# Silu of four feed-forward tiles by Tanh and a product on VectorE, with new call lists

**Trace summary.** How to read it: one execution, slowest core, us unless ns; L and a number is a source line. 1 busy time by engine, 2 the same in 40 slices (tenths; PEclk the granted TensorE clock), 3 DMA queues, 4 the chain that set the end, 5 groups by cost and what they waited for, 6 DMA issues and landing times.

```text
span 203.8 us, 3179 instructions
## 1 busy us (share of the span) xinstructions
PE 163.1 (80%) x904; PEld 120.7 (59%) x908; DVE 178.1 (87%) x315; ACT 162.2 (80%) x295; POOL 100.5 (49%) x172
## 2 busy tenths in 40 slices
PE   6910059924999999999998999999999997870756
PEld 4700055804589858798774498866569664530544
DVE  1899999999999999999999999998667777986952
ACT  4870976997997068995988999999979989898630
POOL 3560589003209113599900073656246847778560
PEclk9995558995599999999999999999999999997578
DMA  4999600000600000000000000000200200324321
GB/s 114 365 387 396 238 2 2 3 0 2 206 0 3 0 0 2 5 2 0 2 4 1 0 0 0 5 0 0 47 12 0 51 0 10 68 31 116 64 77 51
DMA packets 12304, 11.55 MB, mean 57 GB/s; under 512 B 7680, under 2 KB 10368, under 8 KB 12032
## 3 DMA queue, kind: packets, MB, share of 16 engines
q1 hardware_dynamic: 11856, 11.33, 17.9%
q10 hardware_dynamic: 432, 0.03, 0.2%
HBM read 8.69 MB, written 1.05 MB: 48 GB/s over the span
## 4 chain that ended last, share of the span: by engine, by line
PE 60%; DVE 19%; issue 8%; ACT 7%; POOL 4%; POOLq 1%; DVEq 0%; ACTq 0%
PE banks L1659 55%; PE banks L1656 5%; DVE Fs L1209 4%; DVE Ys L1218 4%; DVE nd L1229 2%; DVE banks L1409 1%; DVE decay L1153 1%; DVE wn L1417 1%; DVE tn L1237 1%; POOL wn L568 1%; ACT banks L890 1%; ACT banks L886 1%; ACT wn L912 1%; POOL gap_r L438 1%; DVE dtp L1282 1%
## 5 line engine op out<-in xcount | busy, mean ns | idle before, releaser
L1659 PE MATMUL banks<-inw,uT 128*128 128x8 f32 (+1 forms) x64 | 20.4, 444 | 16.7 <-DVE uT L1256 16.7
L1659 PEld LDWEIGHTS banks<-inw,uT 128*128 128x128 f32 x64 | 11.2, 215 | 23.0 <-issue 22.6
L1209 DVE TENSOR_TENSOR_SCAN Fs<-D,E 128x514 f32<-128x514 f32 x16 | 21.0, 1334 | 0.6 <-POOL D L441 0.5
L1659 PE MATMUL banks<-uT,inw 128*128 128x256 f32 x80 | 20.2, 397 | 0.0
L1302 DVE SCALAR_TENSOR_TENSOR cv<-banks,cols,cv 128x255 f32<-128x255 f32 (+2 forms) x48 | 19.3, 470 | 0.0
L1218 DVE TENSOR_TENSOR_SCAN Ys<-D,Fs 128x514 f32<-128x514 f32 x16 | 18.9, 1203 | 0.0
L500 POOL TENSOR_TENSOR vs<-vv,grow 128x512 f32<-128x512 f32 x4 | 4.5, 1131 | 28.5 <-issue 18.3
L1659 PEld LDWEIGHTS banks<-uT,inw 128*128 128x128 f32 x80 | 15.2, 197 | 3.1 <-issue 1.4
L1659 PEld LDWEIGHTS banks<-vv,skips 128*128 128x128 f32 x128 | 15.2, 192 | 2.1 <-issue 2.0
L1659 PE MATMUL banks<-w2T,wn 128*128 128x256 f16 x64 | 10.4, 320 | 7.6 <-DMA wn<-wn 7.6
L1659 PE MATMUL banks<-b1b,diag 128*128 128x512 f32 x32 | 15.1, 595 | 0.6 <-POOL diag L474 0.6
(11 more groups left out here) (201 smaller groups left out, 478.0 us busy)
## 6 DMA issues: line engine op xcount, KB each, us to landing
wn<-in_w_dram SPq DMA_DIRECT2D x2, 1024.0 KB, 12.7
inw<-in_in_w_dram SPq DMA_DIRECT2D x1, 1160.0 KB, 9.3
vT<-in_kT_dram SPq DMA_DIRECT2D x4, 256.0 KB, 5.0
xcT<-in_xT_dram SPq DMA_DIRECT2D x4, 256.0 KB, 4.9
xn<-in_x_dram SPq DMA_DIRECT2D x4, 256.0 KB, 7.5
out_dram<-ot SPq DMA_DIRECT2D x8, 128.0 KB, 1.7
b1b<-in_b_dram SPq DMA_DIRECT2D x1, 512.0 KB, 6.1
outw<-in_out_w_dram SPq DMA_DIRECT2D x1, 512.0 KB, 12.3
```

Of the source, the lines that this page charges most:

```text
L1209: dve.tensor_tensor_scan(Fs[:, w, k], D[:, w, 0:CT * TS], E[:, b % 2, k].rearrange("p c t -> p (c t)"), 0.0, ALU.mult, ALU.add).then_inc(f ...
L1659: return pe.matmul(dst, lhsT, rhs, start=start, stop=stop)
```

**Starting point.**

| what | value |
|---|---|
| median of 3 runs | 205.1 us (204.43 to 205.75) |
| the profiled execution | 205.91 us, its span 203.8 us |
| TensorE busy | 163.1 us (80%) |
| VectorE busy | 178.1 us (87%) |
| ScalarE busy | 162.2 us (80%) |
| GpSimd busy | 100.5 us (49%) |
| table loads on ScalarE | 24 of 1283 ns |
| mean granted TensorE clock | 0.908 |
| the chain that ended last | PE 60%, DVE 19%, issue 8%, ACT 7%, POOL 4% |

**Computes.**

```python
def bitlinear158(x, w, b):
    xq = act_quant(rms_norm(x))          # rows rounded to 127 steps
    wq = weight_quant(w)                 # weights rounded to -1, 0, 1 times a scale
    return jnp.einsum('bsd,od->bso', xq, wq) + b

h = jax.nn.silu(bitlinear158(x, w1, b1))         # (rows, 1024)
h = jax.nn.gelu(h, approximate=False)
h = layer_norm(h, ln_g, ln_b)
return bitlinear158(h, w2, b2)                   # (rows, 256)
```

**Patch.** For tiles 4 to 7 Silu(a h) is no longer one activation. ScalarE writes Tanh of half the argument to SBUF, VectorE computes (tanh + 1) * h in PSUM, and Gelu reads that with the half scale folded in. The scale of these tiles (`al1`) is halved at its source, and the diagonal matrix of the bias is made with 0.5 in place of 1.0, so that the bias stays as it was. The buffer of Tanh is `own`, free by then. The lists of all five engines and the banks of PSUM (`HOME`) are new. ScalarE's list has 22 table loads where it had 24: the four behind `ffn_gelu(3)` are gone, and two more are in the part before `ffn_silu(0)`. One more `warm` (8 matmuls that nobody reads) stands ahead of the last turns, where it stood at the very end. The counts of the turns share the semaphore of `weight_columns`.

```diff
+        def ffn_half(i):
+            return own[:, i % 2, 0].rearrange("p a t -> p (a t)")
+        FIRST_TANH = 4
...
-                pool.tensor_scalar(diag[:, i % 2], ident[:], ral1[:, i:i + 1], 1.0, ALU.mult, ALU.mult).then_inc(dg_ok, 1)
+                pool.tensor_scalar(diag[:, i % 2], ident[:], ral1[:, i:i + 1], 1.0 if i < FIRST_TANH else 0.5, ALU.mult, ALU.mult).then_inc(dg_ok, 1)
...
             def ffn_silu(i):
                 act.wait_ge(h_ps, i + 1)
-                act.activation(ffn_mid(i), ffn_mid(i), ACT.Silu, scale=al1[:, i:i + 1]).then_inc(S_ok, 1)
+                if i < FIRST_TANH:
+                    act.activation(ffn_mid(i), ffn_mid(i), ACT.Silu, scale=al1[:, i:i + 1]).then_inc(S_ok, 1)
+                else:
+                    if i - FIRST_TANH >= 2:
+                        act.wait_ge(sg_ok, i - FIRST_TANH - 1)
+                    act.activation(ffn_half(i), ffn_mid(i), ACT.Tanh, scale=al1[:, i:i + 1]).then_inc(S_ok, 1)
 
             def ffn_gelu(i):
-                act.wait_ge(S_ok, i + 1)
-                act.activation(ffn_mid(i), ffn_mid(i), ACT.Gelu, accum_out=gsum[:, i:i + 1]).then_inc(G_ok, 1)
+                if i < FIRST_TANH:
+                    act.wait_ge(S_ok, i + 1)
+                    act.activation(ffn_mid(i), ffn_mid(i), ACT.Gelu, accum_out=gsum[:, i:i + 1]).then_inc(G_ok, 1)
+                else:
+                    act.wait_ge(sg_ok, i - FIRST_TANH + 1)
+                    act.activation(ffn_mid(i), ffn_mid(i), ACT.Gelu, scale=al1[:, i:i + 1], accum_out=gsum[:, i:i + 1])\
+                        .then_inc(G_ok, 1)
...
+                dve.tensor_scalar(whalf[:], wmean[:, 0:1], 0.5, None, ALU.mult).then_inc(wmean_ok, 1)
...
+            def ffn_gate(i):
+                dve.wait_ge(S_ok, i + 1)
+                dve.scalar_tensor_tensor(ffn_mid(i), ffn_half(i), 1.0, ffn_mid(i), ALU.add, ALU.mult).then_inc(sg_ok, 1)
...
# ScalarE's list, its end
             turned_y(3, 0)
-            square_y(3, 1)
-            act.preload_act_table_set("silu_and_others")
             ffn_silu(4)
             ffn_square(3)
+            turned_y(3, 1)
             gate_h(3)
-            turned_y(3, 1)
             square_h(3)
+            ffn_gelu(4)
             ffn_silu(5)
-            act.preload_act_table_set("gelu_and_others")
-            ffn_gelu(4)
             gate_h(4)
+            square_h(4)
+            ffn_var(4)
             turned_q1(3)
-            ffn_var(4)
-            square_h(4)
             ffn_gelu(5)
             ffn_var(5)
+            ffn_silu(6)
+            turned_q1(4)
             ffn_square(4)
-            turned_q1(4)
-            act.preload_act_table_set("silu_and_others")
-            ffn_silu(6)
             ffn_square(5)
+            ffn_gelu(6)
             ffn_silu(7)
-            act.preload_act_table_set("gelu_and_others")
-            ffn_gelu(6)
             ffn_var(6)
...
# VectorE's list, near its end (new)
             ffn_shift(3)
+            ffn_gate(4)
...
+            ffn_gate(5)
+            ffn_out(0)
...
             ffn_shift(5)
+            ffn_gate(6)
             ffn_max(4)
...
             ffn_scale(5)
+            ffn_gate(7)
```

More of the change, by code:

```diff
@@ L30 @@
 HOME = {
-    "warm": (6, 2, 1, 5, 0, 4, 4, 3, 3, 6),
+    "warm": (4, 2, 1, 3, 5, 0, 4, 1, 2, 6),
     "cond_sum": 1,
     "weight_sums": 7,
[L34 to L50, removed]
+    "features": (7, 1, 6, 5),
+    "conv_in": ((3, 2), (6, 3), (4, 1), (6, 0)),
+    "conv_turns": ((2, 3), (7, 2), (1, 0), (7, 6)),
+    "gate_in": ((5, 1), (3, 5), (6, 4), (4, 5)),
+    "r2_turns": (0, 4, 7, 7),
+    "scores": (6, 0, 5, 4),
+    "log_decays": (((0, 0), (5, 2)), ((6, 3), (5, 7)), ((6, 0), (0, 4)), ((7, 5), (2, 3))),
+    "running_sums": (4, 1, 2, 5),
+    "within": ((0, 2), (3, 5), (1, 4), (5, 6)),
+    "between": (5, 2, 0, 2),
+    "y_turns": ((5, 2), (1, 0), (2, 7), (2, 3)),
+    "project": (1, 1, 0, 7, 6),
+    "q1_turns": (0, 3, 3, 2, 2),
+    "ffn_up": (2, 6, 2, 0, 4, 0, 6, 2),
+    "weight_columns": 1,
+    "ffn_turns": ((0, 0), (0, 0), (0, 0), (0, 0), (0, 0), (0, 0), (6, 7), (2, 3)),
+    "ffn_down": (7, 3, 4, 5, 0, 1, 4, 5),
 }
@@ L355, in _ @@
             load_xT(0)
+            load_k(1)
+            load_outw()
+            load_x(2)
             load_x(1)
+            load_w2()
+            load_xT(3)
+            load_b1()
+            load_inw()
+            load_xT(1)
             load_xT(2)
-            load_k(1)
-            load_x(2)
+            load_b2()
+            load_k(3)
             load_k(2)
[L361 to L364, removed]
+            load_x(0)
             load_w1()
[L366 to L372, removed]
             load_lng()
             load_lnb()
+            spread_sums(0)
             spread_sums(1)
             spread_sums(2)
+            turn_q2(0)
             spread_sums(3)
-            turn_q2(0)
+            load_x(3)
             turn_q2(1)
+            turn_q2(3)
+            store(0)
             turn_q2(2)
[L381 to L384, removed]
             turn_q2(4)
             turn_q2(5)
+            store(1)
             store(3)
+            store(2)
             store(4)
@@ L608, in _ @@
             ffn_dev(1)
-            norm_y(2, 0)
-            residual_bias(1)
             ffn_diag(2)
             ffn_rms(0)
+            residual_bias(1)
+            ffn_diag(3)
+            ffn_rms(1)
+            ffn_round(0)
             norm_y(2, 1)
-            ffn_rms(1)
-            ffn_diag(3)
+            ffn_dev(2)
             second_ratio(3)
-            ffn_round(0)
-            ffn_dev(2)
+            residual_bias(2)
+            ffn_round(1)
+            norm_h(2)
             state_values(3)
-            norm_h(2)
             quantise_h(2)
             ffn_diag(4)
+            ffn_dev(3)
+            norm_y(3, 0)
+            norm_y(3, 1)
             ffn_rms(2)
[L624 to L627, removed]
             ffn_diag(5)
-            norm_y(3, 1)
             ffn_rms(3)
@@ L945, in _ @@
             make_turn(1)
-            wkv_own(2)
+            act.preload_act_table_set("exp_and_others")
+            gate_x(1)
+            weight_abs(0)
+            wkv_exp(2)
             features(0)
+            weight_abs(1)
+            act.preload_act_table_set("natural_log_exp_and_others")
             softplus_log(0)
-            make_skips()
-            weight_abs(1)
             ratio2(0)
             conv_last_tap(0, 1)
+            exp_a()
             conv_last_tap(0, 0)
+            wkv_own(2)
@@ L954, in _ @@
+            make_D(2)
+            make_turn(2)
+            running_sums(0)
+            recip_seed(1, 0, 2)
+            make_skips()
+            act.wait_ge(wabs_ok, 2)
+            decays(0, 0, 0)
             act.preload_act_table_set("silu_and_others")
             silu_z(0, 0)
[L956 to L962, removed]
@@ L963, in _ @@
-            wkv_own(3)
-            decays(0, 0, 0)
-            make_turn(2)
-            act.preload_act_table_set("silu_and_others")
-            silu_z(0, 1)
-            gate_x(2)
             silu_conv(0, 0)
             silu_conv(0, 1)
-            act.preload_act_table_set("natural_log_exp_and_others")
+            silu_z(0, 1)
+            cross_scores(0)
+            act.preload_act_table_set("exp_and_others")
             decays(0, 0, 1)
-            conv_last_tap(1, 1)
+            decays(0, 1, 0)
@@ L974, in _ @@
+            growths(0)
             wkv_exp(3)
-            growths(0)
-            decays(0, 1, 0)
             features(1)
             decays(0, 1, 1)
+            conv_last_tap(1, 1)
+            gate_x(2)
+            wkv_own(3)
+            square_y(0, 0)
+            act.preload_act_table_set("natural_log_exp_and_others")
             softplus_log(1)
+            turned_y(0, 0)
             conv_last_tap(1, 0)
-            square_y(0, 0)
+            square_y(0, 1)
             make_turn(3)
@@ L995, in _ @@
+            decays(1, 0, 0)
             gate_h(0)
-            act.preload_act_table_set("natural_log_exp_and_others")
-            decays(1, 0, 0)
+            decays(1, 0, 1)
+            make_D(3)
+            decays(1, 1, 0)
+            conv_last_tap(2, 1)
             square_h(0)
-            decays(1, 0, 1)
-            conv_last_tap(2, 1)
-            decays(1, 1, 0)
             decays(1, 1, 1)
             features(2)
-            make_D(3)
+            gate_x(3)
+            act.preload_act_table_set("natural_log_exp_and_others")
@@ L1005, in _ @@
+            softplus_log(2)
+            ratio2(1)
+            square_y(1, 0)
             weight_done(0)
-            softplus_log(2)
-            square_y(1, 0)
+            act.wait_ge(hss_ok, 1)
             square_y(1, 1)
+            turned_q1(0)
+            running_sums(2)
             act.preload_act_table_set("silu_and_others")
             silu_z(2, 0)
-            ratio2(1)
-            gate_x(3)
-            turned_q1(0)
             turned_y(1, 0)
-            running_sums(2)
```

(257 more changed lines are left out.)

159 lines of the change are left out of this document (67 added, 92 removed).

**After the run.** Faster: a run takes 0.81% less time than it did.

The changed kernel took 203.93 us (median of 20 runs, 202.88 to 206.93), the kernel before 205.54 us in 20 runs beside it (204.43 to 207.14). The ratio is 0.9919, with a 95% interval of 0.9893 to 0.9945: 0.8% faster, about 1.6 us. The ratio leaves out four slow runs of the changed kernel (206.07 to 206.93 us), the median does not. The forecast was 202.8 us in a range of 200.0 to 206.3. The profiled execution took 203.3 us with a span of 201.1 us; before they were 205.91 and 203.8 us.

A forecast was written before the change was run, and what follows sets the result against it. TensorE was taken to bound the kernel until near 168 us, then ScalarE and VectorE, with VectorE the tail's new limit. Of 3.8 us of loads saved on the chain about 2.3 stay: 205.1 - 2.3 = 202.8 us, range 200.0 to 206.3.

The forecast's parts named there:

- the class within 1%: Whole kernel: the changed time lies within 1% of the kernel before, chance 0.29.
- faster by over 1%: Whole kernel: the changed kernel beats the kernel before by more than 1%, chance 0.48.
- TensorE sets the pace until 168 us, and new lists can hardly shorten that: Until tile 5's product ends: waits nearly all matmuls, TensorE busy 19.97 of 20 us before 160; lists only shift its start.
- Three table loads on the chain, 3.8 us, are saved: Tail behind 160 us: four ScalarE table loads go, 5.1 us; the three on the chain are 3.8 us.
- VectorE becomes the limit, and 2.3 of the 3.8 us are kept: Tail, 160 to 190 us: four products add 5.2 us, filling VectorE's 5.2 us free; about 2.3 us of saving remain.
- Products behind centres and shifts make ScalarE wait, about 207 us: Tail rival: VectorE's full queue and early loads bring 5.2 us back over 3.8; slower by over 1% got 0.23.
- A load costs 1.28 us: ScalarE's activation table loads: each of the three on the tail's chain takes 1.28 us.

**Why the prediction was right, and where it was not.**

The prediction held: 202.8 us forecast, 203.93 us measured, with the range around it and the right side. The 0.8% lies in the class within 1%, to which it gave 0.29, and not in the likeliest, faster by over 1% (0.48). That the number came so near is in part luck. The prediction built its 2.3 us on saved table loads alone. Of the 2.7 us between the two traces 1.1 come from TensorE's clock at the end, which it did not have, 0.8 from ahead of tile 5's product, and only 0.8 from the part where the loads were saved.

**The main cause.** The gain needs two things at once. The chain reaches GpSimd's last two roundings 1.6 us sooner (193.30 against 194.90), which the Tanh form gives together with its lists, and a second group of 8 idle matmuls, ahead of the last turns, keeps TensorE's clock up, so that what follows takes 5.6 us in place of 6.7. With that second group alone left out, the kernel took 205.93 us, 1.0038 of before: nothing was left of the 0.8%, although the last roundings started as soon as ever. In the new kernel the group is worth 1.2% (0.9919 over 1.0038), about 2.4 us. In the kernel before, two groups ahead of tile 5's second product in place of one behind it were worth 0.34% (0.9966, interval 0.9947 to 0.9985), 0.7 us. The rest of the change is then worth 0.5% with two groups in both kernels (0.9919 over 0.9966). With one group in both, behind tile 5's second product, it loses 0.4% (1.0043). How much of those 0.5% is the Tanh form and how much the lists, no run separates.

**"TensorE sets the pace until 168 us, and new lists can hardly shorten that": right.** Tile 5's first product ended at 167.86 before and at 167.03 after. Over all traces it is 167.0 to 167.7 with the new lists and 167.8 to 168.2 with the old ones, so some 0.5 us came from there.

**"Three table loads on the chain, 3.8 us, are saved": right at the place, wrong as time.** Gelu of tile 6 started 3.7 us sooner (180.24 against 183.96), but 1.1 us of that is the first activation of tile 7, which the new list only moves behind it. With Tanh put into the old lists, that Gelu started 2.0 us sooner, and the kernel took 206.48 us, 0.5% more than before.

**"VectorE becomes the limit, and 2.3 of the 3.8 us are kept": the mis-sized term.** VectorE did fill up, to 9.11 of 10 us between 180 and 190, with products of 1.22 us. But from the end of tile 5's first product to the last roundings the way was 27.0 us before and 26.3 after: 0.8 us kept by these two traces, not 2.3. (It is 26.1 to 26.8 over the four traces with Tanh in the new lists.) Behind Gelu of tile 6 ScalarE did not wait for VectorE. It waited 0.84 us for TensorE's product of tile 7, ran Tanh of tile 7, and waited 0.31 us for GpSimd's rounding of tile 4 to free a buffer, so that the variance pass of tile 6 started only 1.6 us sooner. From that pass on nothing changed, 9.6 us to the roundings in both. The rounding of tile 4 started 0.9 us sooner than before (182.46 against 183.36). One thing that held it back: the new list of SyncE sends tile 2's transpose behind tile 3's and a store (173.43 against 171.78), and ScalarE waited 0.93 us for it ahead of tile 4's square pass. The prediction priced engines and left out buffers. With tile 7's product moved 1.3 us forward its wait was gone, the wait for the buffer was 1.29 us, and the kernel took 204.36 us, no better than the changed kernel; so the product is not to blame alone. Whether the order of the transposes is what costs was not tried.

**"Products behind centres and shifts make ScalarE wait, about 207 us": the rival was real.** It happened in the old lists: ScalarE waited 2.62 us for tile 6's mean, behind the product of tile 7, and the kernel took 206.48 us. In the changed kernel's trace that wait is absent, and the product of tile 7 starts at once when its Tanh is done. With Silu back in the new lists, and ScalarE's calls grouped for it, the kernel took 211.92 us, 3.2% over before; so the new lists don't serve Silu, but what they are worth by themselves that run doesn't price.

**What the prediction did not have: TensorE's clock at the end.** The trace before shows a granted clock of 0.57 between 196 and 200 us, where the last turns and products lie on the chain, and the diff moved an idle group from the very end to ahead of them. The prediction did not mention either. Tile 6's second product, 8 matmuls of 128x256, took 1.91 us at the low level, in the changed kernel with one group, and 1.04 us at the high one, with two. The Trainium skill, in "TensorE: Matmul & The Clock Gate", under the HAM clock gate, says that the default state is throttled and activity releases it. The trace before fits that between 186 and 193 us: 0.53 where TensorE did nothing (186 to 188), and 1.00 again from 193, when it had worked from 189.6 on. It also shows a fall with TensorE at work, to 0.68 and then 0.50 behind 196.

**"A load costs 1.28 us": right.** The Trainium skill's "ScalarE: Activation LUTs", under what a table load costs, adds a drain of about 1.38 us to the load of 1283 ns. In the trace before each of the three loads on the chain took 1.28 us and the calls on both sides stood within 0.03 us of it, so the saving was rightly counted at 1.28 us each.

**What to carry to other kernels.**

When a pass moves to another engine, follow the saved time beyond the next instruction: through the buffer it writes, who frees it, and the order of the queue in which that one stands. Look at the granted clock in the stretch after the last long wait, and at any idle matmuls that a diff moves, before anything is credited to the headline of a change. A change with new lists has to be taken apart in both directions: here Tanh in the old lists and Silu in the new ones were both a loss (1.0047 and 1.0324), and one small call, the second group of idle matmuls, decided whether the whole was a gain.

**What the runs showed of the hardware that was not expected.**

TensorE's clock fell with the engine at work again, after a wait of 2.0 us had already ended. In the kernel before it was 1.00 from 193 to 196 us, of which TensorE was busy 1.13 us, and 0.57 from 196 to 200, of which it was busy 3.49. The changed kernel ends at the high level, and with 8 idle matmuls fewer at the low one. Work that comes sooner can meet the low level longer: from the last roundings on it took 6.7 us before, 7.7 us in the changed kernel with one group, whose roundings start 1.4 us sooner, and 5.6 us in either kernel with two. The kernel with Tanh in the old lists ended at the high level with one group only, 5.6 us, so the number of groups isn't a rule. What it depends on instead, no run isolates.
